# Moving the double norm and the transposes further forward in a context attention stream

**Trace summary.** The page is one execution under the profiler, slowest core; times in us unless marked ns, Lnnn a source line. Parts: engine busy times, 40 slices in busy tenths (PEclk is TensorE's granted clock), DMA queues, the critical chain, the costliest instruction groups (busy, mean ns, idle before and its releaser), DMA issues. The chain is left out here.

```text
span 2527.8 us, 25750 instructions
## 1 busy us (share of the span) xinstructions
PE 1878.0 (74%) x8310; PEld 1102.4 (44%) x8310; DVE 1113.9 (44%) x3402; ACT 699.5 (28%) x1052; POOL 553.7 (22%) x991
## 2 busy tenths in 40 slices
PE   6798978889989568855966596629999943333994
PEld 3233333233345335523542354218888843222773
DVE  3565655556645465555555554630101135552011
ACT  2465545555621140123112211312222210000220
POOL 3424444442000120022003100333112011112302
PEclk8899989999989678867977797759999975555997
DMA  5542223233022401150105021406566521112432
GB/s 155 63 62 39 39 37 42 29 49 52 2 55 63 52 10 56 38 53 28 50 27 51 28 63 24 43 14 218 179 198 191 171 70 34 34 33 83 155 127 77
DMA packets 175093, 176.65 MB, mean 70 GB/s; under 512 B 24038, under 2 KB 163179, under 8 KB 174959
## 3 DMA queue, kind: packets, MB, share of 16 engines
q1 hardware_dynamic: 163087, 157.37, 27.7%
q0 software_dynamic: 9440, 15.28, 2.3%
q10 hardware_dynamic: 2432, 2.36, 0.3%
HBM read 120.68 MB, written 15.07 MB: 54 GB/s over the span
## 5 line engine op out<-in xcount | busy, mean ns | idle before, releaser
L1865 DVE TENSOR_REDUCE ctxat_mx<-banks 128x1 f32<-128x512 f32 x512 | 333.4, 686 | 224.2 <-PE banks L1643 223.0
L1813 ACT ACTIVATE ctxat_probs<-banks 128x1024 f32<-128x1024 f32 x256 | 261.1, 1023 | 190.4 <-PE banks L1664 186.2
L1094 PE MATMUL banks<-mx_w,mx_hidden 128*128 128x256 f32 (+1 forms) x1120 | 251.2, 382 | 4.0 <-ACT mx_hidden L1107 1.2
L1082 PE MATMUL banks<-mx_xt,mx_w 128*128 128x256 f32 (+1 forms) x992 | 238.5, 399 | 9.0 <-DMA mx_b<-in_m_b 9.0
L1107 ACT ACTIVATE mx_hidden<-banks,mx_b 128x256 f32<-128x256 f32 (+1 forms) x248 | 120.8, 487 | 439.8 <-PE banks L1082 439.8
L1094 PEld LDWEIGHTS banks<-mx_w,mx_hidden 128*128 128x128 f32 (+1 forms) x1120 | 202.8, 184 | 46.1 <-ACT mx_hidden L1107 10.1
L1643 PE MATMUL banks<-ctxat_ks,ctxat_qs 99*128 99x512 bf16 x512 | 192.1, 396 | 32.4 <-DVE ctxat_mx L1865 28.8
L121 PE MATMUL banks<-ident,n 128*128 128x128 f32 x160 | 39.4, 427 | 236.0 <-DVE n L112 236.0
L1082 PEld LDWEIGHTS banks<-mx_xt,mx_w 128*128 128x128 f32 x992 | 190.9, 193 | 51.8 <-issue 13.6
L1664 PE MATMUL banks<-ctxat_qs,ctxat_ks 101*128 101x512 bf16 x512 | 155.7, 386 | 2.5 <-DMA ctxat_qs<-ctxat_mt 2.0
L1116 DVE COPY mx_xt<-banks 128x512 f32<-128x512 f32 (+1 forms) x31 | 22.5, 726 | 279.6 <-PE banks L1068 279.6
(11 more groups left out here) (428 smaller groups left out, 2854.1 us busy)
## 6 DMA issues: line engine op xcount, KB each, us to landing
mx_w<-in_m_w SPq DMA_DIRECT2D x62, 1024.0 KB, 6.9
ctxat_ks<-ctxat_kp SPq DMA_DIRECT2D x96, 128.0 KB
ctxat_qs<-ctxat_qp SPq DMA_DIRECT2D x96, 128.0 KB, 4.6
results<-mx_res SPq DMA_DIRECT2D x62, 128.0 KB, 1.7
cmix_wg<-in_gate_w SPq DMA_DIRECT2D x60, 128.0 KB, 2.1
cmix_wu<-in_up_w SPq DMA_DIRECT2D x60, 128.0 KB, 2.3
cmix_wd<-in_down_w SPq DMA_DIRECT2D x60, 128.0 KB, 2.3
at_ks<-at_kp SPq DMA_DIRECT2D x48, 128.0 KB, 7.0
```

The lines of the kernel that those rows point to most:

```text
L1082: ins = nc.tensor.matmul(m.ps[:, 2 + n % 4, 0:rows], k["w1"][:, i % 2, c, f * P:(f + 1) * P], k["xt"][:, i % 2, c, :], start=(c == 0), sto ...
L1094: ins = nc.tensor.matmul(m.ps[0:tiles[t], 6 + u % 2, 0:D], k["hidden"][:, i % 2, f, starts[t]:starts[t] + tiles[t]], k["w2"][:, i % 2, f, ...
L1813: nc.scalar.activation(k["probs"][:, u % 4, :, :], m.ps[:, at:at + 2, :], ACT.Exp)\
L1865: v.tensor_reduce(k["mx"][:, g % 2, n // HG % NT, n % HG:n % HG + 1], m.ps[:, u % 2, :], AX_X, ALU.max)\
```

**Timings so far.**

| what | value |
|---|---|
| median of three runs | 2529.09 us (2528.09 to 2530.24) |
| the profiled execution: its own time, its span | 2529.4 us, 2527.8 us |
| TensorE matmuls busy | 1878.0 us (74%) |
| VectorE busy, of it the row maxima (line 1865) | 1113.9 us (44%), 333.4 us |
| VectorE idle before the row maxima, for TensorE's scores (40 to 760 us) | 223.0 us in 192 waits, longest 19.3 us |
| ScalarE busy, of it the exponentials (line 1813) | 699.5 us (28%), 261.1 us |
| GpSimd busy | 553.7 us (22%) |
| first and last split_max (line 1942) | 83.3 us, 689.9 us |
| lift (line 1757): first, last | 248.3 us, 506.8 us |
| eight value products (line 1678), from 314.46 us | 1.07 us |
| mean granted clock of TensorE | 0.844 |

**Reference program.**

```python
x = x + L0_xcond(layernorm(x), ctx, ctx, tau, delta, ...)   # 4 x 512 x 256, 16 heads of 16
x = x + L0_ffn(layernorm(x), ...)                           # capacity 0
x = x + L1_xcond(layernorm(x), ctx, ctx, tau, delta, ...)
...                                                         # mixtures and causal attention follow

def L0_ffn(h):                 # with capacity 0
    y = h + zeros_like(h)
    return (y - mean(y)) * rsqrt(var(y) + 1e-5) * ln_g + ln_b
```

**Modification.** Slots are changed in the list; no operation is added or taken away. Stat1 moves from 122 and 119 to 133 and 131 units ahead of its job, root1 from 117 to 127.5, lift from 102 to 109, gain from 101 to 108. The two transposes of the normalized rows move from 43 and 40 to 50 and 47 units ahead.

```diff
         if l > 0:
-            for n, slot in enumerate((-122, -119)):
+            for n, slot in enumerate((-133, -131)):
                 order.put(at + slot + 0.5, "stat1", j, n)
-            order.put(at - 117, "root1", j)
-            order.put(at - 102, "lift", j)
-            order.put(at - 101, "gain", j)
+            order.put(at - 127.5, "root1", j)
+            order.put(at - 109, "lift", j)
+            order.put(at - 108, "gain", j)
...
-        for c, (k_at, n_at, q_at, v_at) in enumerate(((-56, -43, -33, -25), (-12, -40, -9, -6))):
+        for c, (k_at, n_at, q_at, v_at) in enumerate(((-56, -50, -33, -25), (-12, -47, -9, -6))):
             order.put(at + n_at, "turn_n", j, c)
```

**Effect.** Change in run time: -1.5%.

The changed kernel took 2491.25 us (median of four runs, 2490.45 to 2492.78) against 2528.59 us (2526.31 to 2530.24) for the kernel before: ratio 0.9854, 95% interval 0.9837 to 0.9871.

A forecast was written before the change was run, and what follows sets the result against it. TensorE's in-order stream was taken to be stopped by waits for split_max behind root1 on GpSimd. Of 36 us about 6 remain, so 30 go, plus 2 for the gain, less 3 for transposes: 29 us, giving 2500 us, range 2491 to 2512.

The forecast's parts named there:

- The main cause: On GpSimd, root1 (10.25 us) runs ahead of split_max, so TensorE waits about 7.7 us at each of four double norms.
- The GpSimd sum: On GpSimd, root1 between bias and key split starts split_max 7.1 us earlier; about 0.6 us wait left, 4.3 in job 5.
- The clock behind the waits: On TensorE, eight value products behind the split_max wait take 1.94 us instead of 1.07; a site costs about 9 us.
- the term for the gain: Gain moved earlier, clear of the next split_max on GpSimd, may give another 2 us.
- The transposes: On TensorE, moved transposes come just behind a select in the shared bank and ahead of a turn; 3 us taken off.
- The way to the other side: On TensorE, 14 moved transposes each stopping it 2.8 us add 39 us against 32 gained: 2536 us; chance of slower 0.02.

**Why the direction and mechanism were right, and which terms were off.**

**The main cause** was the order of two steps on GpSimd. The root of the double norm's variances, 10.25 us of dependent operations on 128x4 elements, stood in front of split_max, about 1 us, which TensorE's next transpose of the maxima ("turn"), and with it the whole stream, waited for; each of four double norms stopped the stream for 7.67 us. With the statistics and the root alone moved forward these waits fell to 1.1 us (4.2 in job 5), the kernel took 2502.23 us instead of 2528.10, and the stream ended 31.1 us earlier, of 40.5 for the whole change. With the root alone moved back, just behind split_max, the waits went away entirely and the kernel took 2500.57 us (ratio 0.9890, interval 0.9873 to 0.9906). So not the distance ahead counts, but what stands in front of the step that is waited for.

**The GpSimd sum was right.** The prediction put root1 into GpSimd's pause behind the bias, and had about 0.6 us of wait left in jobs 4, 6 and 7 and 4.3 us in job 5, where bias, root1 and key split run back to back from the end of the fold. Measured in the changed kernel: 0.66, 0.66 and 0.65 us in jobs 4, 6 and 7, and 3.73 us in job 5.

**The clock behind the waits was sized too low.** The prediction counted about 1.3 us of low clock behind each of the four waits, 36 us with the waits themselves. With statistics and root alone moved, the 16 units behind each of the four waits shrank by 2.98, 0.90, 1.54 and 3.63 us, 9.05 in sum; the granted clock there, as a share of full speed, had been 0.82 to 0.91; it became 1.00 for the three jobs whose wait fell to 1.1 us, and only 0.85 for job 5, whose wait stayed at 4.2 us. The estimate counted one group of products at the low clock; there were more, and at two of the four double norms of the kernel before (jobs 5 and 7) the clock fell a second time, behind the wait for select: from there to the end of the 16 units it was 0.82, and 1.00 at the other two. Of TensorE's clock the Trainium skill says ("TensorE: Matmul & The Clock Gate", section "Part 1: The HAM clock gate") that "the default state is throttled, and activity releases the throttle", with levels of 1.2 and 2.4 GHz. These traces agree on the two levels: eight value products took 1.07 us at a granted clock of 1.00, in a stream without pauses, and 1.94 us at 0.50, behind a wait of 3.7 or 7.7 us. Which level is the default, no run here shows.

**The step that failed most was the term for the gain,** "the earlier gain, clear of the next split_max, may give another 2". It named the wrong operation and missed most of the amount. With lift and gain left at their old slots, all else as in the change, the 16 units behind each of the four turns were 9.07 us longer in sum; with the gain alone left there, 0.55. So it is the lift, 2.06 us on ScalarE, though the lift alone was not moved. It ran right in front of an exponential and of the copy that TensorE's transposes of the value results ("select") wait for: 1.37 us of waiting at each double norm in the kernel before, none in the changed one. With the root moved back, which delays the lift, this wait grew to 3.26 us. The rest of the 2.3 us is the lower clock: with lift and gain at their old slots the 16 units were 2.8, 1.9 and 3.0 us longer at the double norms of jobs 4 to 6, with a clock of 0.91, 0.87 and 0.91, and 1.35 us longer at job 7, with 1.00.

**The transposes cost less than taken off.** The prediction subtracted 3 us for the two transposes of the normalized rows of each job, which also moved forward. Where no double norm runs the move costs some 0.3 us for each job; with the root already moved, the last turn came 0.9 us later. Moved alone they even gained 4.3 us of the stream (the kernel took 2522.57 us): they left the 16 units behind the wait and stood in those before it, which grew by 0.2 us in sum. Read from the list of steps, but not tried: the lift's new slot needs the transposes' move, since the lift overwrites the rows that the preceding job's transposes read and waits for them, and those stood behind the lift's new slot.

**The way to the other side,** a stop of 2.8 us for each of 14 moved transposes, did not come about: where no double norm runs, the two intervals around a job's transposes grew by 0.3 us in sum.

**Summed:** the 16 units with the root and the 16 behind them, at four double norms, gave 41.45 us, where the prediction had 29 for the whole. Of it 32.3 came with statistics and root, 9.3 with lift and gain; the transposes took back 0.1. Against that stand 1.0 us elsewhere in the stream (1.6 us lost where stat1 now runs and 1.9 us gained in job 0 are the largest parts) and 3.9 us behind it. That the time still lies inside the forecast range, by 0.25 us, is in part luck: the stream alone gained 40.5 us, and the loss behind it, which the prediction did not have, brought the sum back.

**What stays open:** the 3.9 us behind the stream. In the profiled executions of the eight kernels that stretch, the same program in all, took 1832.2 to 1841.0 us. The two longest (1840.7 and 1841.0) are the changed kernel and the same with the gain put back, the other six lie between 1832.2 and 1836.9; with one profiled execution of each it is not shown whether the change has a part in it. And about 2 us of job 0's gain also are not the change's, as the same program there took 19.52 us once and 17.57 once.

**What to carry to other kernels.**

On an engine that goes through a fixed list, look at what stands directly in front of each short step that another engine waits for, and move the long step behind it or into the engine's idle time: a 10.25 us step in front of a 1 us one cost 7.67 us each time, and 4.2 units backwards cured it as well as 10.5 forwards. Then look at what waits for the long step itself: moved back, it ended later and delayed the lift. Count the interval behind a wait too; here removing the wait gave 0.9 to 3.6 us more there, by the clock. A move that is worth something alone may be worth nothing beside another, as it only filled the same wait.

**What was not expected of the hardware.**

The engines' course through the stream repeats almost to the hundredth of a microsecond where the clock is full: the interval of 16 units that ends with a job's third turn took 20.22 to 20.24 us in jobs 1 to 5 of all eight kernels. What varies lies where the clock is low: the first full interval of job 0 took 16.09 to 19.62 us, with a granted clock of 0.81 where it took 17.57 and 0.65 where it took 19.49. The clock doesn't order them alone: where it took 16.09 us the clock was 0.79. Nor does the length of a wait tell whether the clock falls: behind the same wait of 1.32 us for select, in one kernel, it fell at two double norms and stayed at 1.00 at the other two. A chain of 36 operations on GpSimd on four elements a partition took 10.25 us, about 0.28 us each, of which the operations themselves are 0.18 to 0.23.
